# Graph attention on eight cores: the opening of the tile loop laid out anew, with more of the edges on ScalarE and the sums of squares in pairs 22 to 29

**Profile.** One profiled execution on the slowest core, in us unless ns is written; L12 is line 12 of the kernel. 1 busy time (PEld: TensorE's weight loads), 2 busy tenths in 40 slices (PEclk: granted clock), 3 DMA queues, 4 the chain that ended last, 5 costly groups with the idle time before them and its releaser, 6 DMA issues.

```text
span 157.2 us, 4167 instructions; the slowest of 8 cores (154.7 to 157.2 us)
## 1 busy us (share of the span) xinstructions
PE 138.5 (88%) x1614; PEld 123.5 (79%) x1614; DVE 142.4 (91%) x389; ACT 119.1 (76%) x159; POOL 1.1 (1%) x10
## 2 busy tenths in 40 slices
PE   5889495888879999999999999999999999999710
PEld 1568284777769988999999999999999999899500
DVE  4389958999999999999999999999999999689960
ACT  3119365079999999999989989999999999334410
POOL 2000000000000000000000000000000000000000
PEclk9999959999999999999999999999999999999995
DMA  6789999999999999999999999999999400001120
GB/s 63 217 213 392 303 323 308 326 343 346 321 328 346 328 340 306 316 340 327 328 317 331 340 344 327 342 348 329 334 344 336 165 19 0 4 2 33 33 67 13
DMA packets 7655, 39.85 MB, mean 254 GB/s; under 512 B 848, under 2 KB 2128, under 8 KB 3664
## 3 DMA queue, kind: packets, MB, share of 16 engines
q1 hardware_dynamic: 7632, 39.56, 76.8%
HBM read 39.03 MB, written 0.52 MB: 252 GB/s over the span
## 4 chain that ended last, share of the span: by engine, by line
PE 51%; DVE 22%; DMA 12%; issue 7%; SPq 3%; ACT 1%; DVEq 0%; ACTq 0%
PE psum L466 26%; PE psum L464 24%; DMA adj_ring<-adj_t 12%; DVE scrap L578 3%; DVE parts L621 3%; DVE prod L610 3%; DVE masks L641 2%; DVE masks L646 2%; DVE edge L636 1%; DVE y L772 1%; DVE o L795 1%; SPq L238 1%; DVE stats L777 1%; SPq L246 1%; ACT parts L327 1%
## 5 line engine op out<-in xcount | busy, mean ns | idle before, releaser
L464 PE MATMUL psum<-parts,masks 128*128 128x258 f16 x512 | 119.6, 275 | 7.5 <-DVE masks L646 5.2
L466 PE MATMUL psum<-parts,masks 128*128 128x129 f16 x1024 | 119.6, 223 | 0.0
L466 PEld LDWEIGHTS psum<-parts,masks 128*128 128x128 fp8e4 x1024 | 100.6, 98 | 7.2
L319 ACT ACTIVATE sign<-s_row,s_neg 128x1024 int8<-128x1024 f32 x62 | 67.3, 1136 | 0.0
L464 PEld LDWEIGHTS psum<-parts,masks 128*128 128x128 fp8e4 x512 | 50.8, 99 | 9.5 <-DVE masks L646 6.6
L636 DVE TENSOR_SCALAR edge<-adj_ring 128x2048 uint8<-128x2048 int32 (+1 forms) x31 | 30.3, 978 | 2.3 <-DMA adj_ring<-adj_t 2.3
L646 DVE SCALAR_TENSOR_TENSOR masks<-edge,masks 128x512 uint32<-128x512 uint32 x32 | 21.9, 684 | 0.1
L641 DVE SCALAR_TENSOR_TENSOR masks<-edge,sign 128x512 uint32<-128x512 uint32 x32 | 21.9, 684 | 0.0
L621 DVE TENSOR_TENSOR parts<-prod,parts 128x1032 f16<-128x1032 f32 x16 | 19.6, 1226 | 0.1
L610 DVE TENSOR_TENSOR prod<-x_all,vk 128x1032 f32<-128x1032 f32 x16 | 19.5, 1226 | 0.0
L327 ACT CAST parts<-prod 128x1032 f16<-128x1032 f32 x16 | 16.9, 1054 | 3.1 <-DVE prod L610 3.0
(11 more groups left out here) (83 smaller groups left out, 64.8 us busy)
## 6 DMA issues: line engine op xcount, KB each, us to landing
adj_ring<-adj_t SPq DMA_DIRECT2D x31, 1024.0 KB, 25.3
x_all<-x_groups SPq DMA_DIRECT2D x8, 516.0 KB, 23.5
adj_ring<-adj_t SPq DMA_DIRECT2D x2, 512.0 KB, 10.6
xt_own<-x_t SPq DMA_DIRECT2D x1, 512.0 KB, 7.7
x_rows<-x_own SPq DMA_DIRECT2D x1, 512.0 KB, 26.4
out<-o SPq DMA_DIRECT2D x8, 64.0 KB, 1.5
par<-params SPq DMA_DIRECT2D x1, 128.0 KB, 26.0
par<-params SPq DMA_DIRECT2D x1, 66.0 KB, 2.6
```

The source lines that it names most:

```text
L319: nc.scalar.activation(sign[:, p % SIGN_RING, k * R:(k + 1) * R], s1_row[:], ACT.Sign, bias=s2_neg[:, t:t + 1], scale=-1.0).then_inc(sign_ ...
L464: nc.tensor.matmul(acc_pos(b), mask(0), part(0, 0, PARTS), start=(t == 0), stop=(t == TILES - 1), skip_group_check=True)
L466: last = nc.tensor.matmul(acc_neg(b), mask(1), part(1, lo, lo + DA), start=False, stop=(t == TILES - 1 and lo > 0), skip_group_check=True)
```

**Starting point.**

| | before |
|---|---|
| time, median of 3 runs | 158.68 us (158.59 to 159.34) |
| profiled execution | 158.94 us, span 157.2 us (cores 154.7 to 157.2) |
| TensorE matmul busy | 138.5 us, 88% |
| VectorE busy | 142.4 us, 91% |
| ScalarE busy | 119.1 us, 76% |
| DMA | 39.85 MB, 16 engines full from about 10 to 118 us |
| chain that ended last | PE 51%, DVE 22%, DMA 12%, issue 7% |

**Reference program.**

```python
# x (8192, 128) f32, adj (8192, 8192) int32, W (128, 128), b_W (128), a_vec (256), b_a (1)
h = x @ W.T + b_W
a1, a2 = a_vec[:128], a_vec[128:]
e = (h @ a1)[:, None] + (h @ a2)[None, :] + b_a[0]
e = jnp.where(e > 0, e, 0.2 * e)                  # leaky ReLU
scores = jnp.where(adj > 0, e, -9e15)
h_prime = jax.nn.softmax(scores, axis=1) @ h
out = layernorm(x + h_prime)
```

**Change tried.**

- The first x load brings 4 tiles instead of 8; the next 4 come behind the first adjacency pair, and the later groups of x are loaded and used later (`RANGES`, `X_AFTER`, `SCORES_AT`, `SCALES_AT`).
- Products, high and low parts of the first quad are made two tiles at a time; edges, signs and masks of pair 0 tile by tile, and TensorE starts on tile 0 when its own masks are there. The second sign of pair 0 moves to ScalarE.
- For pairs 1 to 8 VectorE writes the edges of a pair after the negative mask of the pair before, not between its two masks.
- ScalarE writes half of the edges of all odd pairs and of pairs 2, 6, 10, 14, 18 and 22: 22 pairs instead of 14.
- The 8 sums of squares on ScalarE move from pairs 3, 5, 9, ..., 29 to pairs 22 to 29.
- The reductions for the range flag move from behind pair 30 to the end of pair 31, behind `rest_of_rows`.
- The dummy matmuls that keep TensorE busy early are dealt out differently (3, 1, 8 become 5, 2, 6).

```diff
 LAST = 6
-AHEAD = 12
+AHEAD = 10
 QUAD = 4
 PROD_RING = 2
-SHARED = 5
+EARLY_PAIRS = 8
+LATE_PAIR = 24
 EDGE = 0x38
...
         SCORES_AT = [[] for p in range(PAIRS)]
-        for t in range(GROUP, 2 * GROUP):
-            SCORES_AT[0].append(t)
-        for t in range(2 * GROUP, 4 * GROUP):
-            SCORES_AT[t // 4 - 3].append(t)
-        for t in range(4 * GROUP, TILES):
+        for n, at in enumerate([0, 1, 2, 3, 4, 5, 6, 8, 9]):
+            SCORES_AT[at] += range(QUAD * (n + 1), QUAD * (n + 2))
+        for t in range(5 * GROUP, TILES):
             SCORES_AT[t // PAIR - AHEAD].append(t)
-        X_AFTER = [0, 1, 3] + [g * PPG - AHEAD + 1 for g in range(4, GROUPS)]
-        SQUARES_AFTER = [3] + [g * PPG + 1 for g in range(1, GROUPS)]
-        PRODUCT_AT = {2: 2, 3: 3}
-        PRODUCT_AT.update({2 * q - 4: q for q in range(4, QUADS)})
-        HIGH_AT = {3: 2}
-        HIGH_AT.update({2 * q - 2: q for q in range(3, QUADS)})
-        SCALES_AT = {1: 1, 3: 2}
-        SCALES_AT.update({g * PPG - 5: g for g in range(3, GROUPS)})
-        FACTORS_AT = {1: 1, 3: 2}
-        FACTORS_AT.update({g * PPG - 6: g for g in range(3, GROUPS)})
+        RANGES = [(0, QUAD), (QUAD, GROUP)] + [(g * GROUP, (g + 1) * GROUP) for g in range(1, GROUPS)]
+        def range_of(q):
+            return q if q < 2 else q // 2 + 1
+        X_AFTER = {1: 2, 3: 3, 5: 4, 7: 5}
+        X_AFTER.update({(r - 1) * PPG - AHEAD - 1: r for r in range(6, GROUPS + 1)})
+        SQUARES_AT = {22 + g: g for g in range(GROUPS)}
+        PRODUCT_AT = {1: 1, 3: 2, 4: 3, 6: 4, 7: 5}
+        PRODUCT_AT.update({2 * q - 4: q for q in range(6, QUADS)})
+        HIGH_AT = {2: 1, 4: 2, 5: 3, 7: 4, 8: 5}
+        HIGH_AT.update({2 * q - 2: q for q in range(6, QUADS)})
+        LOW_AT = {2: 1, 4: 2}
+        LOW_AT.update({2 * q - 1: q for q in range(3, QUADS)})
+        SCALES_AT = {1: 1, 3: 2, 5: 3, 7: 4}
+        SCALES_AT.update({(r - 1) * PPG - 5: r for r in range(5, GROUPS + 1)})
+        FACTORS_AT = SCALES_AT
...
-            return p >= SHARED and p % 2 == 1
+            return p % 2 == 1 or (p % 4 == 2 and p < LATE_PAIR)
...
-            def x_load(g):
-                sp.dma_start(x_all[:, g * GROUP:(g + 1) * GROUP, :].rearrange("p t d -> p (t d)"), x_groups[g]).then_inc(x_in[g], 16)
+            def x_load(r):
+                lo, hi = RANGES[r]
+                g, at = lo // GROUP, lo % GROUP
+                sp.dma_start(x_all[:, lo:hi, :].rearrange("p t d -> p (t d)"),
+                             x_groups[g, :, at * DA:(at + hi - lo) * DA]).then_inc(x_in[r], 16)
...
                         sp.dma_start(adj_ring[:, 0, k * R:(k + 1) * R], adj_t[0, :, k * R:(k + 1) * R]).then_inc(first_in[k], 16)
+                    x_load(1)
                 else:
...
                 if p in X_AFTER:
-                    x_load(X_AFTER.index(p) + 1)
+                    x_load(X_AFTER[p])
                 if p == PAIRS // 2:
...
-            def column_factors(g):
-                some = slice(g * GROUP, (g + 1) * GROUP)
-                act.wait_ge(s2_done, (g + 1) * GROUP)
-                if g == 0:
+            def column_factors(r):
+                lo, hi = RANGES[r]
+                act.wait_ge(s2_done, hi)
+                if r == 0:
                     act.wait_ge(tops_step, 2)
-                nc.scalar.activation(v[:, 0, some], s2_neg[:, some], ACT.Exp, bias=tops[:, 2:3], scale=-1.0).then_inc(v_exp, 1)
-                nc.scalar.activation(v[:, 1, some], s2_neg[:, some], ACT.Exp, bias=tops[:, 3:4], scale=-SLOPE).then_inc(v_exp, 1)
+                nc.scalar.activation(v[:, 0, lo:hi], s2_neg[:, lo:hi], ACT.Exp, bias=tops[:, 2:3], scale=-1.0).then_inc(v_exp, 1)
+                nc.scalar.activation(v[:, 1, lo:hi], s2_neg[:, lo:hi], ACT.Exp, bias=tops[:, 3:4], scale=-SLOPE).then_inc(v_exp, 1)
...
+            def first_high_parts(k):
+                act.wait_ge(first_prod, k + 1)
+                nc.scalar.copy(parts[:, k * PAIR:(k + 1) * PAIR, :, 0:DA], prod[:, 0, k * PAIR:(k + 1) * PAIR, :, :]).then_inc(first_hi, 1)
             def high_parts(q):
-                act.wait_ge(prod_done, q + 1)
+                act.wait_ge(prod_done, q)
                 if 2 * q >= PART_RING:
...
-                act.wait_ge(top_col, g + 1)
+                act.wait_ge(top_col, g + 2)
                 if g >= 1:
...
             column_factors(0)
-            high_parts(0)
             own_scores_out(0)
+            first_high_parts(0)
             own_scores_out(1)
-            high_parts(1)
+            first_high_parts(1)
             act.wait_ge(s1_sb, 2)
...
                 if p >= 1:
-                    for k in range(PAIR):
-                        signs(p, k)
+                    signs(p, 0)
+                signs(p, 1)
                 if on_scalar(p):
...
                     high_parts(HIGH_AT[p])
-                if p in SQUARES_AFTER:
-                    sum_of_squares(SQUARES_AFTER.index(p))
+                if p in SQUARES_AT:
+                    sum_of_squares(SQUARES_AT[p])
                 if p == 4 * PPG:
...
             nc.tensor.matmul(psum[:, 6, 8:9], index_row[:], mean_of[:, 0:1], start=True, stop=True).then_inc(index_ps, 1)
-            keep_busy(3)
+            keep_busy(5)
             pe.wait_ge(first_top, 2)
             nc.tensor.matmul(psum[:, 7, 0:2], mean_of[:], top_part[:], start=True, stop=True).then_inc(tops_ps, 1)
-            keep_busy(1)
+            keep_busy(2)
             pe.wait_ge(xt_in, 16)
...
             last.then_inc(s1_col_ps, 1)
-            keep_busy(8)
+            keep_busy(6)
...
             pe.wait_ge(w2_sb, 1)
-            pe.wait_ge(s1_col_step, 1)
             pe.wait_ge(index_sb, 1)
...
                 p = t // PAIR
-                if t % PAIR == 0:
+                if t == 0:
+                    pe.wait_ge(first_neg, 1)
+                elif p == 0 or t % PAIR == 0:
                     pe.wait_ge(neg_done, p + 1)
-                if t % QUAD == 0:
-                    pe.wait_ge(lo_done, t // QUAD + 1)
+                if p < QUAD // PAIR:
+                    pe.wait_ge(first_lo, p + 1)
+                elif t % QUAD == 0:
+                    pe.wait_ge(lo_done, t // QUAD)
...
                 for b in range(BLOCKS):
+                    if t == 0 and b == 6:
+                        pe.wait_ge(s1_col_step, 1)
                     last = tile_sums(t, b)
...
                 for t in tiles:
-                    if t % GROUP == 0:
-                        dve.wait_ge(x_in[t // GROUP], 16)
+                    if t in (0, QUAD):
+                        dve.wait_ge(x_in[t // QUAD], 16)
+                    elif t % GROUP == 0:
+                        dve.wait_ge(x_in[t // GROUP + 1], 16)
                     if t >= SCRAPS:
...
             nc.vector.tensor_reduce(top_part[:, 0:1], s2_neg[:, 0:FIRST], AX.X, ALU.min).then_inc(first_top, 1)
-            column_scores(range(FIRST, GROUP - FIRST))
+            column_scores(range(FIRST, QUAD))
             dve.wait_ge(tops_ps, 1)
...
             nc.vector.tensor_scalar(tops[:, 4:5], psum[:, 7, 1:2], TINY, None, ALU.max).then_inc(tops_step, 1)
-            column_scores(range(GROUP - FIRST, GROUP))
             dve.wait_ge(tops_step, 3)
...
-            def column_scales(g):
-                some = slice(g * GROUP, (g + 1) * GROUP)
-                if g == 0:
+            def column_scales(r):
+                lo, hi = RANGES[r]
+                if r == 0:
                     dve.wait_ge(tops_step, 3)
-                nc.vector.tensor_copy(x_all[:, some, D:DA].rearrange("p t a -> p (t a)"), tops[:, 4:5].to_broadcast([P, GROUP])).then_inc(top_col, 1)
+                nc.vector.tensor_copy(x_all[:, lo:hi, D:DA].rearrange("p t a -> p (t a)"), tops[:, 4:5].to_broadcast([P, hi - lo])).then_inc(top_col, 1)
                 dve.wait_ge(tops_done, 1)
-                dve.wait_ge(v_exp, 2 * (g + 1))
-                nc.vector.tensor_scalar(vk[:, :, some], v[:, :, some], tops[:, 5:6], W_TOP, ALU.mult, ALU.mult).then_inc(vk_done, 1)
+                dve.wait_ge(v_exp, 2 * (r + 1))
+                nc.vector.tensor_scalar(vk[:, :, lo:hi], v[:, :, lo:hi], tops[:, 5:6], W_TOP, ALU.mult, ALU.mult).then_inc(vk_done, 1)
+            def x_times_v(out, lo, hi):
+                return nc.vector.tensor_tensor(out, x_all[:, lo:hi, :].rearrange("p t (a d) -> p t a d", a=1).to_broadcast([P, hi - lo, 2, DA]),
+                                               vk[:, :, lo:hi].rearrange("p m (t a) -> p t m a", a=1).to_broadcast([P, hi - lo, 2, DA]),
+                                               ALU.mult)
+            def first_product(k):
+                lo, hi = k * PAIR, (k + 1) * PAIR
+                dve.wait_ge(top_col, 1)
+                dve.wait_ge(vk_done, 1)
+                x_times_v(prod[:, 0, lo:hi, :, :], lo, hi).then_inc(first_prod, 1)
...
-                some = slice(q * QUAD, (q + 1) * QUAD)
-                dve.wait_ge(vk_done, q * QUAD // GROUP + 1)
```

(102 more changed lines are left out.)

**After the run.** Run time went up by 7.4%.

The changed kernel takes 170.70 us (median of 4, 170.45 to 171.33) against 158.80 us before: 1.0742 times as long, 95% interval 1.0716 to 1.0768. The profiled execution took 170.45 us with a span of 167.4 us on its slowest core, against 158.94 and 157.2 us. So 10.2 us of the loss lie in the span, and a little over 1 us outside it, where no view shows it.

What follows compares the result with a forecast made beforehand. VectorE's masks bound TensorE before pair 9, TensorE runs without a gap after it, and the end hangs on ScalarE as well. The late first scale gave 158.7 + 3.8 = 162.5 us, range 159.3 to 164.6.

Steps and rivals of the forecast that it cites:

- TensorE's start: Opening: fewer early masks and loads put TensorE's first tile near 16.8 us instead of 18.8, pair 9 near 56 instead of 59.8.
- ScalarE until pair 12: Early part: ScalarE needs about 23 us from near 37 us, beginning pair 12 at 60.6 us instead of 62.3.
- ScalarE behind pair 12: From pair 12 to the last edges: work grows from 67.6 to 73.8 us, ending near 134.4 us, 2.8 us later.
- From the last edges to the first scale: Masks until 135.8 us, rest_base and ranges until 137.4, exponential, table load and warming until 139.1; scale some 4 us late.
- The closing: Behind the first scale: blocks follow its some 4 us delay in a chain; a fallen TensorE clock could add a little.
- The stated other side: ScalarE absorbs the edges in early idle time, never holding up the last masks: about 156.5 us; chance of faster 0.14.

**Why the prediction was wrong.**

The prediction named the right engine and the right direction (slower, chance 0.80) and gave 162.5 us in a range up to 164.6; the time is 170.7 us. The main cause of the 11.9 us is that ScalarE, with eight more half edges and with all eight sums of squares at the end, comes to its last edges (the adjacency of pair 31 as bytes, which the last masks need) 6.3 us later than before (start at 136.81 us instead of 130.50), and that the range reductions behind them hold up the first scale, with which the closing begins on ScalarE, to 142.80 us instead of 134.97. With squares, range reductions and edges put back one after the other the time fell from 170.7 to 166.9, 163.4 and 160.3 us, against 158.9 us before. The step that failed is the time at which ScalarE finishes its last edges (forecast 134.4 us, measured 137.9), in which its waits for adjacency, 2.9 us, were put at nothing; two smaller terms were missing behind it, the slower closing and the time outside the span.

- **TensorE's start.** Forecast: first tile near 16.8 us, and pair 9 near 56 us instead of 59.8. Measured: first tile at 13.80 us on the slowest core, against 18.76, but pair 9 only at 58.41 us. Its masks were ready at 56.9 us, and TensorE, whose clock was 0.50 from 54 to 56 us behind a wait of 1.96 us, came 1.5 us late for them. The early start itself reached nothing: with the opening alone (squares, range reductions and edges as before) TensorE gave its lead of 32 matmuls at 20 us back until 60 us, VectorE came to the masks of pair 9 at 59.16 us against 59.13 before, and the kernel took 160.3 us, 0.76% more than before.
- **ScalarE until pair 12.** Forecast: it begins pair 12 at 60.6 us. Measured: 61.27 us, 0.7 us later.
- **ScalarE behind pair 12: the step that failed first.** The prediction counted 73.8 us of work and no idle time, so last edges ending at 134.4 us. The work was right; it left out 2.9 us of waiting for adjacency (0.34, 0.70 and 1.85 us, the last one at pair 18). 61.3 + 73.8 + 2.9 = 138.0, and they end at 137.9. With half of the edges on ScalarE it is ScalarE that meets the adjacency first, and the DMA engines are full in both kernels (from 60 to 80 us a share of 0.99 at 321 GB/s after, of 0.98 at 322 GB/s before), so being early could bring no adjacency sooner. With the squares put back alone, ScalarE does three of them before pair 12, and it no longer waits for adjacency behind it. The Trainium skill, "DMA: Bandwidth & Descriptors", section "Where 436 GB/s comes from", puts the HBM limit for one core at about 358 GB/s. The trace stays some 10% below that in this stretch, with its engines full.
- **From the last edges to the first scale.** Forecast: 4.7 us for masks, `rest_base`, ranges, exponential, table load and warming. Measured: from 137.9 to 142.80 us, 4.9 us; this step held. With the range reductions put back too, behind the squares, the time fell by another 3.5 us. The table load took 1.28 us. The Trainium skill, "ScalarE: Activation LUTs", section "What ACT_TABLE_LOAD costs", gives about 1283 ns for the load, and the trace agrees. The drain of about 1380 ns that it adds for a switch does not show here, as the exponential ahead of the load starts at 141.17 us and the instruction behind it at 142.69 us.
- **The closing: the second step that failed.** The prediction had the first scale 4.1 us late (139.1 against 134.97), put 3.8 us into its sum, and let the clock "add a little" with no term of its own. TensorE waited 0.84, 2.24 and 1.65 us for the last masks and 1.21 us for the first `num` (the sum of a block, which VectorE makes from its scale). Its granted clock was 0.50 from 140 to 149 us, and the closing, from the first scale to the last, took 13.6 us instead of 11.9 (means of the cores). With dummy matmuls in those waits the clock stayed at 1.00, the closing took 12.3 us, and the time fell by 1.0 us. So 1.0 to 1.3 us are the clock's (1.6 us by the ratios to the kernel before). The remaining 0.4 us of the closing lie in its first blocks: from the first scale to the third it is 3.4 us with the waits filled, and 3.1 us in the kernel before.
- **Outside the span.** The profiled executions differ by 11.5 us, their spans by 10.2 us. A difference of 1.3 us (by the slowest cores; 1.7 by the means) lies in none of the views; in the kernel with squares and range reductions put back it was 2.3 us (4.0 us against 1.7). The prediction had no term for it. Over all executions it is 1.8 us in the kernel before, 2.4 us with the opening alone and 2.8 us in the changed kernel; moving the squares alone in the kernel before leaves it at 1.8 us. Its cause is open.
- **The stated other side**, that ScalarE would absorb the edges in its early idle time and the time would be 156.5 us, did not hold. The idle time is there, and most of it was used: behind 20 us ScalarE of the slowest core waited 10.7 us for column scores in the kernel before and 2.7 us in the changed one. But the changed kernel waited 6.9 us for adjacency, where the kernel before waited at most 0.2 us: work can use idle time only where its input has arrived.

In short, the sum of the 11.5 us between the profiled executions, by means of the cores: 8.1 us to the first scale (142.0 against 133.9; forecast 4.1), 1.7 us in the closing (13.6 against 11.9; forecast none in the sum), and 1.7 us outside the span (forecast none).

The late squares alone are enough for the larger part of the loss: moved alone in the kernel before they cost 7.0 us (166.0 us). Put back alone in the changed kernel they give 3.8 us (166.9 us), about as much as the range reductions (3.5 us) and the edges (3.2 us) behind them. So the shares depend on the order in which things are put back, and they do not add up as separate costs. The two figures for the squares differ in two places. In the kernel before the late squares moved the first scale by 5.3 us and lengthened the closing by 1.7 us; putting them back in the changed kernel moved the first scale by 3.6 us, close to the 2.9 us for which ScalarE no longer waited for adjacency, and left the closing as it was (13.7 us), since the late range reductions still kept TensorE waiting. Putting back the range reductions or the edges alone was not tried.

**What to carry to other kernels.**

On an engine that is busy nearly all the time, work that nobody waits for is still not free to move. Where it stands it may fill a wait (for a product, for a transfer); taken away, the wait stays, and at its new place its whole duration is added. Before moving it to the end, add up the engine's work from the last point at which it had to wait, and see whether that sum ends before its last result is wanted. An earlier start on the bound engine is worth only what the engines that feed it gain in throughput: here, with the opening alone, 4.0 us of earlier start (means of the cores) had come to nothing at 60 us. And do not put small reductions between the last big piece of work and a table load that the closing needs.

**What the runs showed of the hardware.**

In the changed kernel TensorE's clock fell to 0.50 after a series of short waits, the longest of 2.24 us, and stayed there for some 9 us, from 140 to 149 us, in which TensorE was mostly busy. Small matmuls of zeros into unused PSUM columns (125 columns, 108 of them in all four waits) kept it at 1.00, though waits of 0.3 to 0.6 us remained. Filling three of the four waits moved the fall to the fourth and gave no time back. A wait of one length did not always have one effect: in the changed kernel a single wait of 1.96 us, until 53.1 us, was followed by a clock of 0.50 from 54 to 56 us, and with the opening alone a wait of the same 1.96 us, until 55.6 us, left the clock at 1.00 (slowest core of each).
